# Second attention scored by head pairs in 32-row groups, with a rearranged front and new engine orders

## What was changed

`scores1` and `scoresT` now take two neighbouring heads in a piece and alternate between their 32-row groups; both heads write their own bank, and the piece waits until both banks of the pair before are free. `scoresT` takes the keys in 32 rows for all heads, and the padded copies, their zeros and their DMAs are gone; the load of `spread`, which came after them in the same buffer, moves forward. In the front each piece of low-rank factors has its own semaphore, the rope table is loaded ahead of the last two pieces, `fold` moves behind four `roped` pieces and uses one bank, in quarters, and eight multiplications of zeros stand in three places, where four stood at the start. The first guess of the inverse square root takes one instruction instead of two. All four lists of pieces are new.

```diff
-WARM = 4
+WARM, WARM_FOLD, WARM_TURN = 3, 3, 2
...
 TENSOR_ORDER = (
-    "foldw*2 foldo foldw*2 xT0 foldo roped*5 values scores roped scores roped xT0 scores roped turnp*2 scores "
...
+    "foldw*2 xT0 foldw*2 roped*4 foldo*2 values scores roped scores roped foldo roped foldo turnp xT0 scores*2 "
...
+    "max1 fill1*2 max1 token1 max1 again1 attn1 exp1 max1 project1 exp1 max1 again1 exp1 max1 out1 exp1 max1 "
...
                 def fold_w(n):
-                    pe.wait_ge(lora_loaded, 16 * len(WPIECES))
+                    pe.wait_ge(lora_loaded[n], 16)
...
+                def fold(n):
+                    half = n // 2
+                    if n == 0:
+                        pe.wait_ge(lora_o_loaded, 32)
+                        pe.wait_ge(spun_ready, 2)
+                    if n == 2:
+                        pe.wait_ge(fold_copied, 1)
+                    for j in range(2 * n, 2 * n + 2):
+                        mm = pe.matmul(bank[6][:, j % 4 * D:(j % 4 + 1) * D], lora_oa[:, j * P:(j + 1) * P], lora_ob,
+                                       start=True, stop=True)
+                    if n % 2:
+                        mm.then_inc(fold_psum, 1)
...
-                def scores1(u):
-                    s, h, g, j = h1_of(u)
-                    rows = slice(PAD1 * j, PAD1 * (j + 1))
...
-                    if u >= 2:
-                        pe.wait_ge(max1_ready, u - 1)
-                    for t in range(T):
-                        mm = pe.matmul(bank[2 + u % 2][:, t * S:(t + 1) * S], turn1[s][0][rows, g, t * P:(t + 1) * P],
-                                       turn1[s][1][rows, g, :], start=True, stop=True)
-                    mm.then_inc(scores1_psum, 1)
+                def scores1(n):
+                    s, h, g, j = h1_of(2 * n)
+                    pe.wait_ge(turned1_out, 4 * s + (2 if n and g < 2 else 4))
+                    if n:
+                        pe.wait_ge(max1_ready, 2 * n)
+                    for t in range(T):
+                        for b in range(2):
+                            rows = slice(PAD1 * (j + b), PAD1 * (j + b + 1))
+                            mm = pe.matmul(bank[2 + b][:, t * S:(t + 1) * S], turn1[s][0][rows, g, t * P:(t + 1) * P],
+                                           turn1[s][1][rows, g, :], start=True, stop=True)
+                            if t == T - 1:
+                                mm.then_inc(scores1_psum, 1)
...
-                def scoresT(u):
-                    s, h, g, j = h1_of(u)
-                    rows, k = slice(PAD1 * j, PAD1 * (j + 1)), turn1[s][1]
-                    if j < NALONE[s]:
-                        rows, k = slice(0, P), k_alone[s][:, j]
-                        pe.wait_ge(alone_ready[s][g // 2], 16 * NALONE[s])
...
+                def scoresT(n):
+                    s, h, g, j = h1_of(2 * n)
+                    pe.wait_ge(again_ready, 2 * n // HPG + 1)
+                    pe.wait_ge(*((exp1_ready, 2 * n) if n else (hid0_ready, 2 * C0)))
+                    for t in range(T):
+                        for b in range(2):
+                            rows = slice(PAD1 * (j + b), PAD1 * (j + b + 1))
+                            mm = pe.matmul(bank[b][:, t * S:(t + 1) * S], turn1[s][1][rows, g, t * P:(t + 1) * P],
+                                           turn1[s][0][rows, g, :], start=True, stop=True)
+                            if t == T - 1:
+                                mm.then_inc(scoresT_psum, 1)
...
-                clear(0)
+                pool.dma_start(spread, a["spread"]).then_inc(spread_loaded, 16)
...
-                    step(dve.tensor_scalar(r.bitcast(I32), v.bitcast(I32), 1, None, ALU.logical_shift_right))
-                    yield from after()
-                    step(dve.tensor_scalar(r.bitcast(I32), r.bitcast(I32), -1.0, float(0x5F3759DF), ALU.mult, ALU.add))
+                    step(dve.tensor_scalar(r.bitcast(I32), v.bitcast(I32), -0.5, float(0x5F3759DF), ALU.mult, ALU.add))
```

More of the change, by code:

```diff
@@ L79 @@
 TENSOR_ORDER = (
-    "foldw*2 foldo foldw*2 xT0 foldo roped*5 values scores roped scores roped xT0 scores roped turnp*2 scores "
-    "turnp*2 roped outs roped scores outs roped turnp*2 roped turnp*2 outs values scores*2 turnp*2 outs roped "
-    "scores roped outs turnp*2 roped scores roped outs turnp*2 roped scores*2 turnp*2 roped outs turnp*2 roped "
-    "outs roped scores outs turnp*2 project0 turnp scores*2 turnp project0 turnp*2 outs scores outs turnp*2 outs "
[11 rows of a table removed]
-SCALAR_ORDER = (
[L97 to L100, removed]
[3 rows of a table removed]
@@ L105 @@
-VECTOR_ORDER = (
[L106 to L109, removed]
[12 rows of a table removed]
+    "foldw*2 xT0 foldw*2 roped*4 foldo*2 values scores roped scores roped foldo roped foldo turnp xT0 scores*2 "
@@ new lines @@
+    "turnp roped turnp*2 roped scores outs roped outs roped turnp*2 roped turnp*2 outs scores*2 values turnp*2 "
+    "roped outs roped scores*2 outs turnp*2 roped turnp*2 roped outs scores*2 outs turnp*2 roped turnp*2 roped "
+    "outs scores roped turnp*2 roped outs scores*2 outs turnp*2 project0 turnp*2 scores outs turnp*2 project0 "
[10 rows of a table added]
+SCALAR_ORDER = (
+    "highw ropek highw*2 high*3 foldo highw values exps*2 scale exps*2 scale*3 exps*2 foldo exps*2 pair scale*3 "
+    "pair scale exps*2 scale*2 exps values pair exps*3 pair scale*3 pair scale exps*4 pair scale*2 pair scale*2 "
+    "exps*3 scale*2 pair exps*3 pair scale*4 exps pair exps scale exps scale*2 exps*2 pair exps scale exps*2 pair "
[4 rows of a table added]
@@ L123 @@
+VECTOR_ORDER = (
+    "side0*11 sumw*2 side0*2 side1*3 sumw*2 side1 spin*3 sum*3 side1 low side1 low*2 side1 spin max side1 spin "
+    "max*2 spin side1 inv side1 max inv spin side1 probT side1 inv*2 side1 max*2 probT spin max*2 spin inv "
+    "probT*2 spin inv*3 max spin probT*2 max spin inv*2 probT max probT max*3 spin inv*2 probT*2 spin inv*2 max*3 "
+    "probT*2 spin probT max inv*2 probT spin max*3 inv*2 probT*2 spin probT spin inv*2 probT max*2 spin max inv*2 "
[10 rows of a table added]
 POOL_ORDER = (
-    "loww*3 load0 loww sum high low sum*2 high*2 low sum*2 high low*2 foldo*2 high sum*2 low sum high*2 low*2 "
@@ L125 @@
-    "low1*5 sum*2 high low high*2 low*2 sum high low1*3 sum low high sum low1*2 high sum high low*2 sum*2 low1*2 "
-    "high*2 sum low*2 low1*5 high low*2")
[3 rows of a table added]
 def pieces_of(order):
@@ L248, in transformer_layers @@
                   for n in range(2)] for area in (kT_area[:, :], w1_0h[:, :])]
-        NALONE = (HPG - 1, HPG)
-        k_alone = [area[:, 0:NALONE[s] * G1 * S].rearrange("p (j g s) -> p j g s", j=NALONE[s], g=G1)
-                   for s, area in enumerate((wqkv0, w1_0l))]
         v1 = [aT_area[:, n * T * NH1 * PAD1:(n + 1) * T * NH1 * PAD1].rearrange("p (t h c) -> p t h c", t=T, h=NH1)
@@ L278, in transformer_layers @@
         x_loaded = [signal(f"x_loaded{s}") for s in range(NS)]
-        lora_loaded, ident_loaded, lora_o_loaded = signal("lora_loaded"), signal("ident_loaded"), signal("lora_o_loaded")
+        lora_loaded = [signal(f"lora_loaded{n}") for n in range(len(WPIECES))]
+        ident_loaded, lora_o_loaded = signal("ident_loaded"), signal("lora_o_loaded")
         wq_loaded = [signal(f"wq_loaded{n}") for n in range(len(WPIECES))]
@@ L312, in transformer_layers @@
             "qkv1_psum", "qkv1_ready", "stacked1", "turned1", "turned1_out"))
-        alone_zeroed = [signal(f"alone_zeroed{s}") for s in range(NS)]
-        alone_ready = [[signal(f"alone_ready{s}{n}") for n in range(G1 // 2)] for s in range(NS)]
         scores1_psum, max1_ready, again_psum, again_ready, scoresT_psum, exp1_ready, group_psum, o1_ready = map(
@@ L439, in _ @@
                     sp.dma_start(wq_raw[:, c], a["wqkv0"][:, c]).then_inc(wq_loaded[n], 16)
-                    if n == 0:
+                    if n == 2:
                         sp.dma_start(x_in[:, 1], a["x"][:, 1]).then_inc(x_loaded[1], 16)
@@ L461, in _ @@
                 for s in range(NS):
[L462 to L469, removed]
-                for s in range(NS):
                     sp.wait_ge(y_ready, s + 1)
@@ L490, in turn_xn, with zeros_by @@
                     tr.then_inc(xT_psum[s], 1)
+                def zeros_by(n):
+                    for _ in range(n):
+                        pe.matmul(bank[7][:, 0:S], cw1[:, 0, :], cw1[:, :, :].rearrange("p t c -> p (t c)"), start=True,
+                                  stop=True)
                 def fold_w(n):
@@ L522, in roped @@
                         pe.wait_ge(spun_ready, r)
-                    if r in (1, 2):
-                        pe.wait_ge(fold_copied, 3 - r)
                     if r == XT_AT:
@@ L589, in outputs0 @@
                     if p == 0:
-                        pe.wait_ge(spun_ready, 2)
+                        pe.wait_ge(fold_copied, 2)
                     if p >= 1:
@@ L699, in fill1 @@
                     tr.then_inc(turned1, 1)
```

(71 more changed lines are left out.)

## The program it belongs to

```python
x = x + L0_attn(layernorm(x))   # 16 query heads, 4 key heads of 64, rope, low-rank additions to all four weights
x = x + L0_ffn(layernorm(x))    # 8 experts of 512, the best 2 weighted
x = x + L1_attn(layernorm(x))   # 16 heads of 8 dimensions, no scale in front of the softmax
x = x + L1_ffn(layernorm(x))    # 32 experts of 64, the best 4, and a shared one
# the core of L1_attn:
energy = einsum('bqhe,bkhe->bqhk', q, k)
attn = softmax(energy, axis=-1) / sqrt(128)
out = einsum('bihv,bvhd->bihd', attn, v)
```

## The kernel as it stood

| | |
|---|---|
| median of 3 runs | 249.83 us (249.33 to 250.28) |
| profiled execution, its own time | 249.06 us |
| its span (core 3, slowest) | 247.3 us (all cores 244.7 to 247.3) |
| PE busy | 233.3 us (94%), 1902 instructions |
| DVE busy | 185.1 us (75%) |
| ACT busy | 150.0 us (61%) |
| POOL busy | 58.3 us (24%) |
| chain that ended last | PE 78%, DVE 10%, ACT 6%, DMA 2%, issue 2%, ACTq 1% |

### Profiler output for the unedited kernel

The page is one execution under the profiler, slowest core; times in us unless marked ns, Lnnn a source line. Parts: engine busy times, 40 slices in busy tenths (PEclk is TensorE's granted clock), DMA queues, the critical chain, the costliest instruction groups (busy, mean ns, idle before and its releaser), DMA issues.

```text
span 247.3 us, 5601 instructions; the slowest of 8 cores (244.7 to 247.3 us)
## 1 busy us (share of the span) xinstructions
PE 233.3 (94%) x1902; PEld 199.8 (81%) x1902; DVE 185.1 (75%) x624; ACT 150.0 (61%) x394; POOL 58.3 (24%) x104
## 2 busy tenths in 40 slices
PE   6697799999999999999999999998999989999995
PEld 4577687777778678999999988966666788999995
DVE  3457978879878972867469867575698899899672
ACT  2233878898989999453465643676557933733140
POOL 1215859969897020020000000000000000000000
PEclk9999979999999999999999999999999999999999
DMA  5998800022013997050000200440340000000000
GB/s 121 324 269 281 290 4 3 1 85 56 33 36 89 337 298 258 0 183 1 0 3 1 64 3 0 175 167 0 78 150 34 3 0 0 4 0 3 0 21 24
DMA packets 5929, 21.01 MB, mean 85 GB/s; under 512 B 1493, under 2 KB 2854, under 8 KB 5006
## 3 DMA queue, kind: packets, MB, share of 16 engines
q1 hardware_dynamic: 4654, 10.95, 15.4%
q0 software_dynamic: 864, 9.24, 11.0%
q10 hardware_dynamic: 384, 0.46, 0.8%
HBM read 19.47 MB, written 0.26 MB: 80 GB/s over the span
## 4 chain that ended last, share of the span: by engine, by line
PE 78%; DVE 10%; ACT 6%; DMA 2%; issue 2%; ACTq 1%
PE bank L652 11%; PE bank L483 9%; PE bank L478 9%; PE bank L479 7%; PE bank L480 7%; PE bank L856 6%; PE bank L596 6%; PE bank L564 4%; PE bank L744 4%; PE bank L713 3%; PE bank L758 3%; PE bank L608 3%; DMA aT_area<-in_lora_ob 2%; ACT probs L1002 2%; PE bank L839 2%
## 5 line engine op out<-in xcount | busy, mean ns | idle before, releaser
L1032 ACT ACTIVATE h_area<-bank,b 128x256 f32<-128x256 f32 x64 | 25.5, 477 | 25.5 <-PE bank L480 16.1
L1067 ACT ACTIVATE k_area<-bank,b 128x256 f32<-128x256 f32 x34 | 15.9, 475 | 26.2 <-PE bank L480 26.1
L652 PE MATMUL bank<-w,h_area 128*128 128x128 f32 x256 | 30.9, 276 | 0.0
L995 ACT ACTIVATE probs<-bank,nmax 128x256 f32<-128x256 f32 x64 | 29.9, 488 | 1.3 <-DVE nmax L1326 1.1
L652 PEld LDWEIGHTS bank<-w,h_area 128*128 128x128 f32 x256 | 29.7, 192 | 0.3
L1002 ACT ACTIVATE probs<-probs,rsums 128x256 f32<-128x256 f32 x64 | 28.0, 527 | 1.9 <-DVE rsums L1334 1.9
L478 PE MATMUL bank<-xT_l,w_h 128*128 128x256 f32 x88 | 26.0, 295 | 0.6 <-DVE stage L1625 0.6
L480 PE MATMUL bank<-xT_h,w_h 128*128 128x256 f32 x88 | 25.3, 288 | 0.0
L1302 DVE COPY probs<-bank 128x512 f32<-128x512 f32 x32 | 21.2, 685 | 3.5 <-PE bank L483 3.4
L1326 DVE TENSOR_REDUCE nmax<-bank 128x2 f32<-128x512 f32 x32 | 20.6, 681 | 0.7 <-PE bank L564 0.6
L1046 ACT ACTIVATE probs<-bank 128x512 f32<-128x512 f32 x32 | 18.1, 597 | 4.7 <-PE bank L744 4.3
(11 more groups left out here) (215 smaller groups left out, 559.8 us busy)
## 6 DMA issues: line engine op xcount, KB each, us to landing
stage<-in_w SPq DMA_DIRECT2D x4, 544.0 KB, 5.5
w_h<-in_w POOLq DMA_DIRECT2D x1, 2176.0 KB, 15.8
stage<-in_w SPq DMA_DIRECT2D x4, 512.0 KB, 5.1
w<-in_w SPq DMA_DIRECT2D x1, 2048.0 KB, 14.5
w_0h<-in_w POOLq DMA_DIRECT2D x1, 2048.0 KB, 9.8
w_0l<-in_zeros POOLq DMA_DIRECT2D x1, 2048.0 KB, 9.0
wqkv<-in_zeros POOLq DMA_DIRECT2D x1, 1536.0 KB, 12.8
w<-in_w SPq DMA_DIRECT2D x1, 1088.0 KB, 11.3
```

The costliest lines, as they stand in the source:

```text
L652: mm = pe.matmul(bank[4 + ee % 2][:, t * D:(t + 1) * D], hT[:, (ee % 2) * 4 + c, t * P:(t + 1) * P], w2_0[:, 4 * (ee % E0) + c, :], start= ...
L995: act.activation(prob[:, i % 4, t, :], s_bank(i)[:, t * S:(t + 1) * S], ACT.Exp, bias=nmax[:, i % 4, t:t + 1], accum_out=psums[:, i % 4, t ...
L1032: act.activation(hT[:, c % 8, :], bank[n % 2][:, c % 2 * S:(c % 2 + 1) * S], ACT.Gelu, bias=b1_0[:, c % C0:c % C0 + 1]).then_inc(hid0_read ...
```

## Timing with the edit

Slower: a run takes 2.6% more time than it did.

The changed kernel takes 256.27 us (median of 4 runs, 255.36 to 257.18), the kernel before 249.68 us beside it: a ratio of 1.0262 with a 95% interval of 1.0219 to 1.0304. Comparisons leave out executions in which one die ran longer than the other, so a ratio can rest on fewer runs than the median beside it.

A forecast was written before the change was run, and what follows sets the result against it. TensorE was taken to bound the kernel where the change acts; 249.8 less 5 us for score pairs and 2.5 for the front gave about 242.3 us, 80% range 236.5 to 248.5; the shorter square root's few tenths were not subtracted.

The forecast's parts named there:

- 24 pairs, 0.4 us saved on each, half of it counted, 5 us: Second attention: 24 of 32 score pairs on the path save 9.6 us of TensorE, buried ones 1 more; 5 counted.
- The price of a pair: Second attention: two heads' four score matmuls in alternating 32-row groups cost 0.5 us instead of 0.9, start of 0.2 included.
- The rival named in the prediction: Second attention: lockstep spends the saving, and the fold merely moves; about 251.5 us; slower by over 0.5% had chance 0.12.
- 9.6 us of waiting: Second attention, rival's term: TensorE waits about 0.6 us for each of 16 transposed pairs, filled by nothing.
- 9.6 and 1 us saved: Second attention: TensorE time saved by 24 pairs on the path, and by the first sequence's plain scores buried in expert work.
- The front, 2.5 us gained by moving the output fold behind the first rope products: Front: moving the fold off the chain frees up to 3.4 us; loads, splits and zero products take part; 2.5 counted.
- as the rival had it: Front: the rival's second claim, that the output fold merely moves into the first attention; part of its 251.5 us.

## Review

### Why the prediction was wrong

The forecast was 242.3 us, 7.5 us faster; the kernel became 6.6 us slower.

**Main cause.** In the second attention TensorE's granted clock falls from 2.4 to 1.2 GHz, because the transposed scores now come as products over 32 rows. Before, seven of eight heads' transposed scores ran over all 128 rows, with keys padded by zeros. The slowest profiled core of the changed kernel ran at 0.50 from 168 to 178 us and from 186 to 202 us; the kernel before stood at 1.00 in this whole stretch, on all eight cores. With the padded keys put back alone, the changed kernel took 250.3 instead of 256.27 us, and the clock in these stages was 1.00 again on seven of eight cores. Taking the padded keys out of the kernel before, and nothing else, raised it from 249.77 to 252.57 us and brought the fall on all eight. The DMAs that write the key copies came and went with the padding; that the rows do it and not these DMAs is argued, not shown apart. The zero rows looked like wasted work, and with them the engine kept its speed.

**The step that failed: 24 pairs, 0.4 us saved on each, half of it counted, 5 us.** The price of a pair was right at full clock: 0.5 us was forecast, and pairs took 0.38 to 0.52 on the chain, once 0.23 right behind another pair. The sum assumed that the clock would stay at 1.00, as both stages of before showed it, although the change replaced the very products that ran there. At half clock a pair takes 0.72 us, and everything else on the engine slows as well: 16 output products take 1.86 instead of 1.07 us. From the last expert product of the first FFN to the first of the second, the stretch that holds most of the second attention, all cores took 40.8 or 40.9 us before; the changed kernel's took 43.0 to 47.4. What the pairs save at a held clock no run shows. With the padded keys back seven of eight cores took 39.7 or 39.8 us, but there only the plain scores, 8 of the 24 pairs, still run in alternating row groups, and the new order has two heads of transposed scores already done ahead of this stretch, about 0.9 us by the 0.43 us that such a head took before. So of the gain of 5 us nothing is seen there that the moved work does not explain.

**The rival named in the prediction, pairs in lockstep leave TensorE waiting, 251.5 us:** the sign was right, and its mechanism was not the main one. Its time does not follow from its terms either: 9.6 us of waiting against 9.6 and 1 us saved would be about 248.8. With pairs kept and only the padded keys back, TensorE was less busy (12.69 of 15 us) than with the change whole (13.31), yet on seven of eight cores the clock held. Idle gaps are not needed: in the kernel before without padded keys TensorE was busy for 7.62 of the 8 us ahead of the fall, and with the heads of the changed kernel taken one by one, 32 rows kept, the clock still fell on every core. But the gaps are not harmless. With pairs and padded keys the clock fell for some three microseconds on one core of eight, and on four of eight when the five added zero products were left out as well; each of the five took about 1.5 us longer in the stretch between the FFNs (41.2 or 41.3 us). The kernel before, without pairs, lost it there on none. That pairs make the fall over 32 rows worse is likely, since 32 rows cost 2.8 us without them and 6.0 with them, and with heads one by one the changed kernel took 254.33 us (251.95 to 256.29) instead of 256.27; how much is theirs is open.

On the clock, the Trainium skill, "TensorE: Matmul & The Clock Gate", Part 1, says that a monitor sets the ratio by how busy the engine has recently been. If busy means the busy time of the profile, 7.62 us of 8 should have held the clock, as 7.93 did in the kernel before; the trace disagrees and the measurement decides: the kernels that held it and lost it differ in the rows of the products far more than in busy time. The same page, Part 3, says that small products in different row groups run at the same time; the trace agrees, with 0.67 us for the eight products of two pairs, 0.084 each, against 0.12 us for each full product behind another.

**The front, 2.5 us gained by moving the output fold behind the first rope products:** true on some cores only, and the slowest core sets the time. The last expert product of the first FFN started at 158.6 to 161.1 us before. With the change it starts at 156.5 to 157.0 us on three cores, at 159.7 on one, and at 161.3 to 162.2 on four. On the slowest of these four the products run at half pace (0.21 us for a rope product, 0.12 later) until after 20 us, and the added zero products (2.86 and 1.71 us) and the weight folds (3.02 us, on the earliest core 1.66) run ahead of the first rope product, which starts at 15.0 us; on the earliest core it starts at 10.8. The 15.0 us are still 1.4 us ahead of the 16.4 on the slowest core of before. But half of the fold follows on the chain at 20.45 us for 1.43 us, so in part it merely moved, as the rival had it. In the profiled execution with padded keys back, two cores of this late kind ended at 248.2 and 248.6 us and five others near 243; that is why even with the clock held in the second attention the time was 250.3 and not some five microseconds less. The forecast read the chain of one core at one state of the clock.

### What to carry to other kernels

Before shrinking the rows of a matmul, ask what else keeps TensorE's clock up in that stage; a padded product that costs the same time may pay for itself, so compare the granted clock there and not only the instruction times. A time set by the slowest of several cores does not take the mean of a gain: look at all cores' spans, and count a gain in the front only if no core can miss it. An experiment that takes the suspect out of the old kernel alone is worth as much as one that puts it back into the new one: here the first, without pairs, showed that the clock falls without long idle gaps, which the second could not show. And look at every core before saying that a clock held: with the padded keys back it held on seven of eight.

### What was not expected of the hardware

- The clock fell to half on an engine shown busy for 7.62 of 8 us, and held on one busy for 12.69 of 15 us; the difference was 32 against 128 rows in the transposed scores, with the DMAs that come with the latter.
- Like work did not always have the same outcome: with the padded keys back, one core lost its clock after 48 products and 6.61 busy us of 8, and another kept it after as many.
- Two pairs in 32-row groups, one behind the other, took 0.44 and 0.23 us, 0.084 us a product; the twelve 64-row products of the first attention took 0.076 each before. So 32 rows were no cheaper a product than 64.
- Zero products did not always bring TensorE to full pace: on the slowest core it worked without a break from 1.6 us, with eight multiplications of zeros among the work, and a product still took 0.21 us at 20 us, where it took 0.12 later; on another core of the same execution the full pace had come by 5.2 us.
